# Attention and routed experts on eight cores: 64-row key, value and query projections side by side, and where the row maxima stand among them

## The chip, the cores and the metric

The kernel runs on all 8 cores of one Trainium2 chip, as one launch. The metric is the device time of the slowest core in microseconds (us). The cores don't exchange anything; each computes 256 of the 2048 rows of the output.

## The reference, cut to what matters

```python
xn = layernorm(x)                                  # x: 2048 x 128
q, k, v = split(xn @ w_qkv.T)                      # 16 heads of 64
q = q * cos + rotate_half(q) * sin + fenc          # fenc = fourier @ w_fproj.T + b_fproj
k = k * cos + rotate_half(k) * sin + fenc
attn = softmax(q @ k.T / 8)
out = x + (attn @ v) @ w_out.T + b_out + moe(xn)   # 8 experts, the top 2 of each row
```

`rotate_half` puts the odd elements of a head first, negated, and the even ones behind them. Everything is float32.

## The kernel before, in words

**Tiling.** A core owns 256 query rows (`OWN`) and needs the keys and values of all 2048 rows. The 16 heads are taken as 8 pairs p, one head on partitions 0 to 63 and the other on 64 to 127. A pair has 8 turns, each of two blocks of 128 keys, so there are 64 turns t in all. Projections and scores use a rounded float32 form (`F32R`) in a high part and a low part, and each product is three matmuls (high by high, high by low, low by high).

**What a turn has.** The order is written out by `make_plan` as one list of events, and every engine walks through that list and does its own share of each event:

- `S` t: the scores of turn t, 16 matmuls with 64 rows of weights each, the two heads side by side (`scores`). ScalarE takes the exponential of them. Before `S` t starts, the exponential of turn t-1 must be done.
- `O` t: probabilities times values, float32 matmuls with 64 weight columns each (16 records for two turns). The `O` of turns t-2 and t-1 follow `S` t in the even turns (`values`).
- `mx` p, c, i, h: scores of 128 queries i against the 512 keys of chunk c for head h, one matmul of 64 rows and 512 columns into one slot of the ring, only so that VectorE can take the maximum of each row (684 ns). Heads h = 0 and 1 come as a pair, and TensorE waits until both slots are free before the first. The even turns do i = 0 and the odd ones i = 1. After the eighth, VectorE joins the parts in `mwide`, and `mq` turns that into the subtrahend `mq` that the scores of the next pair of heads use.
- `kk` p, c: the keys of chunk c, three matmuls of 128 rows and 512 columns into one of two `k_bank`s. Then VectorE makes `k_sin` (the bank by `swapped`), the bank by `cos`, and the bank plus `fenc`. Four DMAs on SP's queue move `k_sin` to `k_turn` with its rows reordered. Two turns later, at `kf`, VectorE adds `k_turn` to the bank, ScalarE rounds it to `kh`, and at `kl`, in the even turn behind it, VectorE takes the low part. `kk` of chunk n waits for the `kl` of chunk n-2, which frees the bank.
- `v` g, s: values of two blocks for two pairs of heads, six matmuls of 128 rows and 256 columns, copied out by ScalarE. `qp` p: the queries of a later pair, 12 matmuls. `den` and `pj`: the sums and the output projection of the pair just ended.

**The ring.** `ring` is three banks of PSUM. `mx`, `v`, `qp`, `mq`, `den`, `pj` and a few others take its slots in turn. A fill waits until what was in its slot before has been read (`wait_read`), and the semaphores count the reads of VectorE, of ScalarE and of the `mq` copies.

**The order before** of turns 16 to 23, which repeats every 8 turns up to turn 39 (`kl` 3 stands ahead of the rest in turn 23):

```
16  S  mx(c0,i0)  O O  oc fold kl0          17  S  mx(c0,i1)  kf1  kk2  v
18  S  mx(c1,i0)  O O  den kl1              19  pj pj  S  mx(c1,i1)  kf2  kk3  v
20  S  mx(c2,i0)  O O  kl2                  21  S  mx(c2,i1)  kf3  qp qs  kk0'  v
22  S  mx(c3,i0)  O O  qh                   23  mx(c3,i1)  S  kl3  v  mq  kf0'  ql'  kk1'
```

A prime marks what belongs to the pair after. From turn 41 on an odd turn has two `v` events of one block each, and from turn 53 no keys are left to make. The names that the change touches are `make_plan`, `FIRST_VALUES_AT`, `RING`, `PLACE`, `slot`, and in TensorE's program `fill` with its branches `kk`, `v`, `qp` and `mq`. In the profile all matmuls stand under line L451, the helper `mm`, so they are told apart by their tiles; VectorE's are L944 (maxima), L955 (`mwide`), L911, L912, L917 (the three steps behind `kk`), L924 (`kf`), L930 (`kl`) and L938, L939 (`qp`); ScalarE's are L678 (exponential), L738 (`kf`) and L756 (`mq`).

Of the kernel before, what the change touches and what calls it, by code (L numbers as in the profile page):

```python
# [8 lines left out]
ALU = mybir.AluOpType  # L9
# [4 lines left out]
P = 128  # L14
# [3 lines left out]
DH = 64  # L18
# [16 lines left out]
GROUP = 2  # L35
# [17 lines left out]
          "v": "act", "ct": "dve", "ex": "dve", "den": "dve", "pj": "dve"}  # L53
# [56 lines left out]
FIRST_VALUES_AT = (0, 0, 0, 1, 1, 3, 3, 5)  # L110
# [7 lines left out]
def make_plan():  # L118
# [59 lines left out]
    for t in sorted({*rows, *cols, *full}):  # L178
# [17 lines left out]
        plan[t] = rows.get(t, []) + cols.get(t, []) + full.get(t, [])  # L196
    return plan

# [21 lines left out]
RING = [ev for ev in EVENTS if in_ring(ev)]  # L220
PLACE = {ev: n for n, ev in enumerate(RING)}
# [13 lines left out]
def block_kernel(nc, x_in, w_in, wv_in, wf_in, wo_in, bo_in, wg_in, wd_in, cos_in, sin_in, swapped_in, four_in,  # L235
                 ident_in, tri_in, earlier_in, out):
    with ExitStack() as ctx:
# [78 lines left out]
        filled = sem("ring_filled")  # L316
# [13 lines left out]
        def slot(ev):  # L330
            return scores_at[:, ev[1] % 2, :] if ev[0] == "xt" else ring[PLACE[ev] % RING_SLOTS]
# [117 lines left out]
        def _(pe):  # L449
# [66 lines left out]
            def fill(ev):  # L516
                kind, to = ev[0], slot(ev)
                if in_ring(ev):
                    i = PLACE[ev]
                    if (kind == "mx" and ev[4] == 0 or kind == "pj" and ev[2] == 0) and i + 1 >= RING_SLOTS:  # L520
                        wait_read(pe, RING[i + 1 - RING_SLOTS])
                    if i >= RING_SLOTS:
                        wait_read(pe, RING[i - RING_SLOTS])
# [100 lines left out]
            for ev in EVENTS:  # L624
# [44 lines left out]
        def _(act):  # L669
# [11 lines left out]
            def handle(ev):  # L681
# [64 lines left out]
                elif kind == "qh":  # L746
# [4 lines left out]
                    act.copy(qh[p % QSETS][:, :], q_sum[:, :]).then_inc(q_high_done, 1)  # L751
                elif kind == "mq":
# [37 lines left out]
        def _(dve):  # L790
# [74 lines left out]
            def handle(ev):  # L865
# [59 lines left out]
                elif kind == "kl":  # L925
# [4 lines left out]
                    dve.tensor_tensor(kl[p % 2][:, at], k_banks[n % 2][:, :], kh[p % 2][:, at].bitcast(F32), ALU.subtract).then_inc(k_rest_done, 1)  # L930
                elif kind == "qp":
# [193 lines left out]
```

## Time and profile before

| | |
|---|---|
| median of 3 runs | 278.33 us (277.73 to 278.64) |
| the profiled execution | 278.31 us, span of its slowest core (core 0) 276.5 us |
| spans of the other cores | 271.8 to 274.1 us |
| TensorE busy | 257.0 us, 93% of the span |
| VectorE busy | 214.7 us, 78% |
| GpSimd busy | 175.2 us, 63% |
| ScalarE busy | 138.2 us, 50% |
| longest part of the chain that ended last | TensorE, 72%; VectorE 15% |

The span is the time from the first to the last instruction of a core. A matmul of the table "timeline" begins when its predecessor frees the array, but its recorded length holds its passage through the array too, so records overlap and the distance from one start to the next is what a matmul costs. The granted clock of TensorE is 1.00 from the first sixth of the span on.

### The profile page before, as it was taken

The page shows a single profiled execution, that of the slowest core. Times are in us where ns is not written, and L with a number is a line of the kernel's source. Part 1 is how long each engine was busy: PE and PEld are TensorE (multiplying, and loading weights), DVE is VectorE, ACT ScalarE, POOL GpSimd, SP SyncE. Part 2 cuts the span into 40 slices and gives each one's busy share as a digit, 9 for nine tenths or more (in the row PEclk, how much of TensorE's full clock was granted, in tenths as well). Part 3 has the DMA queues.
Part 4 walks back from the last instruction along what each step waited for, and adds up shares of the span by engine and source line. Part 5 has one row for each costly group of instructions (what it writes and reads, how often), then busy time and mean ns, then how long its engine had stood idle before and what let it go on. Part 6 is the DMA issues. An engine that isn't in the chain of part 4 may idle for free.

```text
span 276.5 us, 6258 instructions; the slowest of 8 cores (271.8 to 276.5 us)
## 1 busy us (share of the span) xinstructions
PE 257.0 (93%) x2369; PEld 190.2 (69%) x2369; DVE 214.7 (78%) x425; ACT 138.2 (50%) x252; POOL 175.2 (63%) x118
## 2 busy tenths in 40 slices
PE   7299888899899999999999999999999999899994
PEld 7275546677578767876787678777776776577463
DVE  0778586798887898789878987898779878569472
ACT  2257557454446455545554555455556454555121
POOL 0204503468859985998599859985898677633810
PEclk9779999999999999999999999999999999999999
DMA  5996003511221121113111221122111115000000
GB/s 128 281 276 223 7 1 80 155 29 34 68 58 33 31 76 43 36 29 72 44 36 34 70 50 28 40 66 49 30 40 38 42 42 172 20 0 2 0 4 19
DMA packets 10573, 17.20 MB, mean 62 GB/s; under 512 B 2502, under 2 KB 4264, under 8 KB 10288
## 3 DMA queue, kind: packets, MB, share of 16 engines
q1 hardware_dynamic: 10544, 16.81, 23.6%
q8 instruction: 19, 0.31, 0.5%
q14 instruction: 10, 0.08, 0.1%
HBM read 9.33 MB, written 0.13 MB: 34 GB/s over the span
## 4 chain that ended last, share of the span: by engine, by line
PE 72%; DVE 15%; issue 5%; DMA 4%; ACT 2%; SPq 1%; DVEq 0%; ACTq 0%
PE ring L451 21%; PE scores_at L451 21%; PE oT L451 20%; PE k_bank L451 9%; DVE mparts L944 5%; DMA probs<-in_x 2%; DMA k_turn<-k_sin 2%; DVE k_bank L924 1%; DVE kl L930 1%; SPq L427 1%; DVE cos L837 1%; DVE probs L821 1%; DVE k_sin L911 1%; ACT v L764 1%; DVE k_bank L912 0%
## 5 line engine op out<-in xcount | busy, mean ns | idle before, releaser
L367 POOL TENSOR_TENSOR sums<-sums,probs 128x1024 f32<-128x1024 f32 x45 | 107.2, 2383 | 26.3 <-ACT probs L678 23.8
L944 DVE TENSOR_REDUCE mparts<-ring 128x1 f32<-128x512 f32 x128 | 82.2, 684 | 25.0 <-PE ring L451 24.4
L678 ACT ACTIVATE probs<-scores_at 128x1024 f32<-128x1024 f32 x64 | 66.1, 1033 | 57.4 <-PE scores_at L451 57.4
L451 PE MATMUL oT<-probs,v 128*64 128x256 f32 x512 | 62.5, 385 | 0.0
L451 PEld LDWEIGHTS oT<-probs,v 128*64 128x64 f32 x512 | 33.8, 136 | 21.0 <-issue 6.6
L451 PE MATMUL scores_at<-qh,kh 64*128 64x256 f32 x256 | 41.9, 322 | 0.8 <-ACT mq L756 0.5
L451 PE MATMUL scores_at<-qh,kl 64*128 64x256 f32 x256 | 36.4, 279 | 0.0
L451 PE MATMUL scores_at<-ql,kh 64*128 64x256 f32 x256 | 36.3, 278 | 0.0
L451 PE MATMUL scores_at<-mq,share 64*128 64x256 f32 x256 | 36.1, 277 | 0.0
L451 PEld LDWEIGHTS scores_at<-qh,kh 64*128 64x128 f32 x256 | 24.3, 184 | 14.6 <-issue 12.0
L738 ACT CAST kh<-k_bank 128x512 fp32r<-128x512 f32 x32 | 18.9, 591 | 28.1 <-DVE k_bank L924 23.5
L451 PE MATMUL ring<-kh,qh 64*128 64x512 f32 x128 | 28.7, 442 | 3.9 <-ACT logits L765 1.7
L367 POOL TENSOR_TENSOR sums<-probs 128x1024 f32<-128x1024 f32 x7 | 16.7, 2390 | 17.0 <-ACT probs L678 17.0
L451 PEld LDWEIGHTS scores_at<-ql,kh 64*128 64x128 f32 x256 | 24.4, 186 | 0.3
L451 PEld LDWEIGHTS scores_at<-mq,share 64*128 64x128 f32 x256 | 24.5, 186 | 0.0
L451 PEld LDWEIGHTS scores_at<-qh,kl 64*128 64x128 f32 x256 | 24.4, 186 | 0.0
L912 DVE TENSOR_TENSOR k_bank<-k_bank,cos 128x512 f32<-128x512 f32 x32 | 22.1, 690 | 1.6 <-PE k_bank L451 1.5
L924 DVE TENSOR_TENSOR k_bank<-k_bank,k_turn 128x512 f32<-128x512 f32 x28 | 19.4, 693 | 3.7 <-DMA k_turn<-k_sin 3.7
L911 DVE TENSOR_TENSOR k_sin<-k_bank,swapped 128x512 f32<-128x512 f32 x28 | 19.2, 684 | 3.3 <-PE k_bank L451 3.3
L917 DVE TENSOR_TENSOR k_bank<-k_bank,fenc 128x512 f32<-128x512 f32 x28 | 19.6, 700 | 1.2
L451 PEld LDWEIGHTS ring<-kh,qh 64*128 64x128 f32 x128 | 12.3, 184 | 11.7 <-DVE mparts L944 6.8
L451 PE MATMUL ring<-wvh,xh 128*128 128x256 f32 (+1 forms) x64 | 19.2, 299 | 1.0 <-DVE mparts L944 0.9
(131 smaller groups left out, 427.7 us busy)
## 6 DMA issues: line engine op xcount, KB each, us to landing
k_turn<-k_sin SPq DMA_DIRECT2D x112, 64.0 KB, 2.1
w_raw<-in_w SPq DMA_DIRECT2D x6, 192.0 KB, 2.7
probs<-in_x SPq DMA_DIRECT2D x4, 256.0 KB, 6.6
cos<-in_cos SPq DMA_DIRECT2D x4, 256.0 KB, 10.7
sin<-in_sin SPq DMA_DIRECT2D x4, 256.0 KB, 11.5
swapped<-in_swapped SPq DMA_DIRECT2D x1, 1024.0 KB, 14.8
swapped<-in_wd SPq DMA_DIRECT2D x1, 1024.0 KB, 5.0
probs<-in_four SPq DMA_DIRECT2D x4, 196.0 KB
```

What stands on the lines that cost most here:

```text
L367: eng.tensor_tensor(to, to if n > 1 else old, new, ALU.add).then_inc(summed, 1)
L427: sp.dma_start(k_turns[n % 2][to:to + DH // 2, :], k_sins[n % 2][DH * h + 1 - half:DH * (h + 1):2, :])\
L451: return pe.matmul(o, l, r, start=start, stop=stop, skip_group_check=True)
L678: act.activation(probs[:, t % SLOTS, :, :, :].rearrange("p a b c -> p (a b c)"), scores_at[:, :, :].rearrange("p a b -> p (a b)"), ACT.Exp ...
L738: act.copy(kh[p % 2][:, CHUNK * c:CHUNK * (c + 1)], k_banks[n % 2][:, :]).then_inc(k_high_done, 1)
L764: act.copy(v[g % 2][:, s, :], to[:, 0:GROUP * P])
L821: ins = dve.tensor_scalar(x[:, b, :], x[:, b, :], mean_var[:, b, 0:1], stats[:, 2, b:b + 1], ALU.subtract, ALU.mult)
L911: dve.tensor_tensor(k_sins[n % 2][:, :], k, swapped[:, at], ALU.mult).then_inc(k_sined, 1)
L912: dve.tensor_tensor(k, k, cos[:, at], ALU.mult).then_inc(k_roped, 1)
L917: dve.tensor_tensor(k, k, fenc[:, at], ALU.add).then_inc(k_fenced, 1)
L924: dve.tensor_tensor(k, k, k_turns[n % 2][:, :], ALU.add).then_inc(k_summed, 1)
L944: dve.tensor_reduce(mparts[:, OWN_BLOCKS * h + i_q, c:c + 1], to[:, :], AX.X, ALU.max).then_inc(emptied["dve"], 1)
```

## The change

1. In turns 3 to 39 that are odd, have keys to make and exactly one `v` of groups 0 to 2, the full-row matmuls of `kk` and `v` are cut in two halves of 64 rows. In the first half (event `ka`) the upper 64 rows of the keys' product stand beside the lower 64 rows of the values'; in the second half (at `kk`) it is the other way round. Each half is 12 matmuls of 64 rows and 256 columns, which make 6 pairs side by side, so that a turn has 12 pairs, against 3 matmuls of 128 rows and 512 columns and 6 of 128 rows and 256 columns before. The second half waits until the first is done (`half_done`).
2. `qp` becomes `qa` (first half, ahead of `S`) and `qr` (second half, behind `S`), and the turned and plain queries get a slot of their own each. `mq` becomes `mr` and `mq`, one slot and one copy for each head.
3. Order of such an odd turn: `pj` if any, `qa`, `S`, `qr`, `kf`, `ka`, `mx`, and then the rest, `kk`, `v`. In turns 7, 15, 23, 31 and 39: `mx`, `S`, `ka`, `mr`, `mq`, the rest with `kf`, `kk`, `v`.
4. In the even turns 8 to 38 `mx` moves from ahead of the two `O` to the end of the turn.
5. `kl` of chunk 3 moves from the odd turn into the even one ahead of it for pairs 1 to 5.
6. `FIRST_VALUES_AT` moves the values of group 0: one `v` each in turns 3, 5 and 7, where turn 3 had two and turn 5 one.
7. The slot of a ring event is no longer its number modulo 3 but the slot whose holder stands earliest in the list of events (`v` of a joint turn stands last in it, though its slot is taken at `ka`).

```diff
-FIRST_VALUES_AT = (0, 0, 0, 1, 1, 3, 3, 5)
+FIRST_VALUES_AT = (0, 0, 0, 1, 1, 3, 5, 7)
+JOINT_FROM, JOINT_GROUPS = 3, (0, 1, 2)
+MAXIMA_LATE_UNTIL = 40
...
-            if c < CHUNKS - 1:
+            if c < CHUNKS - 1 or p < PAIRS - 2:
                 at(full, b + (LEFT_AT, FIRST_LEFT_AT)[p == 1][c], "kl", p, c)
...
         plan[t] = rows.get(t, []) + cols.get(t, []) + full.get(t, [])
+        if t >= JOINT_FROM and t % 2 and joint_values(full.get(t, [])):
+            plan[t] = side_by_side(t, rows[t], cols.get(t, []), full[t], early)
+        elif t % 2 == 0 and TURNS <= t < MAXIMA_LATE_UNTIL:
+            plan[t] = [ev for ev in plan[t] if ev not in maxima] + maxima
     return plan
+def side_by_side(t, rows, cols, full, early):
+
+    values = joint_values(full)
+    keys = next(ev for ev in full if ev[0] == "kk")
+    turned = [ev for ev in full if ev[0] == "mq"]
+    queries = [ev for ev in full if ev[0] == "qp"]
+    rest = [ev for ev in full if ev[0] not in ("v", "kk", "mq", "qp")]
+    maxima = [ev for ev in rows if ev[0] == "mx" and ev not in early]
+    row = [ev for ev in rows if ev not in maxima]
+    for ev in queries:
+        at = row.index(("S", t))
+        row[at:at + 1] = [("qa", ev[1]), ("S", t), ("qr", ev[1]), ev]
+    start = ("ka", *keys[1:], *values[1:])
+    if turned:
+        row = maxima + row + cols + [start, ("mr", turned[0][1]), turned[0]]
+    else:
+        sums = [ev for ev in rest if ev[0] == "kf"]
+        rest = [ev for ev in rest if ev not in sums]
+        row = row + sums + [start] + maxima + cols
+    return row + rest + [keys, values]
...
+def ring_places():
+
+    place, prior = {}, {}
+    held = [None] * RING_SLOTS
+    for ev in ring_order():
+        at = min(range(RING_SLOTS), key=lambda i: (-1 if held[i] is None else EVENTS.index(held[i]), i))
+        place[ev], prior[ev] = at, held[at]
+        held[at] = ev
+    return place, prior
...
+            def keys_and_values(p, c, first):
+
+                _, g, s = JOINT[p, c]
+                k, to = k_banks[(CHUNKS * p + c) % 2], slot(JOINT[p, c])
+                w_k, w_v = slice(P * K, P * (K + 1)), slice(GROUP * P * g, GROUP * P * (g + 1))
+                of_keys, of_values = ROWS if first else ROWS[::-1]
+                high, low = wh[p % 2], wl[p % 2]
+                for j in range(V_BLOCKS[g]):
+                    to_k, to_v = (t[:, OWN * j:OWN * (j + 1)] for t in (k, to))
+                    at = slice(CHUNK * c + OWN * j, CHUNK * c + OWN * (j + 1))
+                    b = slice(P * (V_BLOCKS[g] * s + j), P * (V_BLOCKS[g] * s + j + 1))
+                    for n, (w, x_k, x_v, u) in enumerate(((high, xh, xh, wvh), (high, xl, xh, wvl), (low, xh, xl, wvh))):
+                        start, stop = first and n == 0 and j == 0, not first and n == 2
+                        if first:
+                            mm(to_k, w[of_keys, w_k], x_k[of_keys, at], start, stop)
+                        last_v = mm(to_v, x_v[of_values, b], u[of_values, w_v], start, stop)
+                        if first:
+                            last = last_v
+                        else:
+                            last_k = mm(to_k, w[of_keys, w_k], x_k[of_keys, at], start, stop)
+                if first:
+                    last.then_inc(half_done, 1)
+                else:
+                    last_v.then_inc(filled, 1)
+                    last_k.then_inc(k_filled, 1)
...
+                elif kind == "ka":
+                    _, p, c, g, s = ev
+                    n = CHUNKS * p + c
+                    wait_place(("v", g, s))
+                    if c == 0:
+                        pe.wait_ge(wl_done, p + 1)
+                    wait_low(pe, n - 2)
...
+                    keys_and_values(p, c, True)
+                elif kind == "kk" and ev[1:] in JOINT:
+                    pe.wait_ge(half_done, 1 + HALVES.index(("ka", *ev[1:], *JOINT[ev[1:]][1:])))
+                    keys_and_values(ev[1], ev[2], False)
...
+                elif kind == "qa":
+                    wait_place(("qp", ev[1]))
+                    wait_place(("qr", ev[1]))
+                    pe.wait_ge(wl_done, ev[1] + 1)
+                    query_halves(ev[1], True)
+                elif kind == "qr":
+                    pe.wait_ge(half_done, 1 + HALVES.index(("qa", ev[1])))
+                    query_halves(ev[1], False)
...
+                elif kind == "mr":
+                    p = ev[1]
+                    wait_place(ev)
+                    wait_place(("mq", p))
+                    pe.wait_ge(mwide_ready, p + 1)
```

## Rows read from the trace of the kernel before

**Rows 1.** Windows of 8 turns: length; busy PE, PEld, DVE, ACT, POOL; clock; DMA

```profile
68.06:95.87 27.81, 26.73 (x273) 20.14 (x274) 23.80 (x42) 14.41 (x24) 22.89 (x16) 1.00 0.22 49
...
151.50:179.31 27.81, 27.62 (x278) 20.90 (x280) 23.95 (x42) 14.79 (x25) 22.43 (x15) 1.00 0.20 47
```

**Rows 2.** Timeline of TensorE, turn 17 into 18: start us, length us, what

```profile
105.82 0.40 PE L451 MATMUL ring<-kh,qh 64*128 64x512 f32 x2
...
106.14 0.50 PE L451 MATMUL k_bank<-xh,wh 128*128 128x512 f32 x1
...
106.94 0.28 PE L451 MATMUL ring<-wvh,xh 128*128 128x256 f32 x1
...
107.73 0.39 PE L451 MATMUL scores_at<-qh,kh 64*128 64x256 f32 x2
107.96 0.28 PE L451 MATMUL scores_at<-ql,kh 64*128 64x256 f32 x2
...
108.67 0.28 PE L451 MATMUL scores_at<-mq,share 64*128 64x256 f32 x2
108.91 0.50 PE L451 MATMUL ring<-kh,qh 64*128 64x512 f32 x2
109.34 1.95 PE L451 MATMUL oT<-probs,v 128*64 128x256 f32 x16
```

**Rows 3.** Timeline of VectorE and ScalarE in the same turns

```profile
106.25 1.29 DVE L944 TENSOR_REDUCE mparts<-ring 128x1 f32<-128x512 f32 x2 [0.81 <-PE ring L451]
...
107.46 0.69 DVE L924 TENSOR_TENSOR k_bank<-k_bank,k_turn 128x512 f32<-128x512 f32 x1
...
108.05 0.68 DVE L911 TENSOR_TENSOR k_sin<-k_bank,swapped 128x512 f32<-128x512 f32 x1
...
108.18 0.59 ACT L738 CAST kh<-k_bank 128x512 fp32r<-128x512 f32 x1 [1.13 <-DVE k_bank L924]
```

**Rows 4.** Timeline, turn 7: maxima right behind `O`, and their reading

```profile
69.87 0.50 PE L451 MATMUL ring<-kh,qh 64*128 64x512 f32 x2
...
70.40 1.29 DVE L944 TENSOR_REDUCE mparts<-ring 128x1 f32<-128x512 f32 x2 [0.25 <-PE ring L451]
```

**Rows 5.** Timeline, turns 18 and 19: what follows the sums

```profile
111.63 0.71 PE L451 MATMUL ring<-wo,o_raw 64*128 64x128 f32 x8
111.75 0.18 DVE L985 RECIPROCAL inverse<-ring 128x4 f32<-128x4 f32 x1 [0.49 <-PE ring L451]
111.97 0.69 DVE L930 TENSOR_TENSOR kl<-k_bank,kh 128x512 fp32r<-128x512 f32 x1
```

**Rows 6.** Timeline, turn 15: last maxima, `mwide`, `mq`, keys

```profile
96.83 2.68 DVE L944 TENSOR_REDUCE mparts<-ring 128x1 f32<-128x512 f32 x4
...
97.68 0.50 PE L451 MATMUL ring<-kh,qh 64*128 64x512 f32 x2
...
99.05 0.38 PE L451 MATMUL ring<-wvh,xh 128*128 128x256 f32 x1
...
99.54 0.43 DVE L955 TENSOR_TENSOR mwide<-mlead,mparts 128x256 fp32r<-128x256 f32 x1
...
100.11 0.41 PE L451 MATMUL ring<-minus,mwide 128*128 128x128 f32 x2
...
100.56 0.37 ACT L756 CAST mq<-ring 128x256 fp32r<-128x256 f32 x1 [0.36 <-PE ring L451]
100.62 0.19 PEld L451 LDWEIGHTS k_bank<-xh,wh 128*128 128x128 f32 x1 [0.24 <-DVE kl L930]
```

**Rows 7.** Groups of instructions: busy us, mean ns, idle before; the queries' first product

```profile
L938 DVE TENSOR_TENSOR q_turn<-ring,sin 128x256 f32<-128x256 f32 x8 | 3.3, 416 | 0.1
```

**Rows 8.** Timeline of VectorE, turn 0: `k_sin` and the sum that waits for its DMA

```profile
40.49 0.69 DVE L911 TENSOR_TENSOR k_sin<-k_bank,swapped 128x512 f32<-128x512 f32 x1
...
45.24 0.70 DVE L924 TENSOR_TENSOR k_bank<-k_bank,k_turn 128x512 f32<-128x512 f32 x1 [2.00 <-DMA k_turn<-k_sin]
```

**Rows 9.** Timeline of TensorE, turn 7: `mq` of the first pair

```profile
72.30 0.41 PE L451 MATMUL ring<-minus,mwide 128*128 128x128 f32 x2 [0.98 <-DVE mwide L955]
```

More of the change, by code:

```diff
@@ L52 @@
 READER = {"xt": "act", "rk": "dve", "hd": "dve", "qp": "dve", "fe": "act", "mx": "dve", "mq": "turn",
-          "v": "act", "ct": "dve", "ex": "dve", "den": "dve", "pj": "dve"}
+          "mr": "turn", "qr": "dve", "v": "act", "ct": "dve", "ex": "dve", "den": "dve", "pj": "dve"}
 RING_SLOTS = 3
@@ L196, in make_plan, with joint_values @@
         plan[t] = rows.get(t, []) + cols.get(t, []) + full.get(t, [])
-    return plan
+        if t >= JOINT_FROM and t % 2 and joint_values(full.get(t, [])):
+            plan[t] = side_by_side(t, rows[t], cols.get(t, []), full[t], early)
+        elif t % 2 == 0 and TURNS <= t < MAXIMA_LATE_UNTIL:
+            plan[t] = [ev for ev in plan[t] if ev not in maxima] + maxima
+    return plan
+def joint_values(full):
+    found = [ev for ev in full if ev[0] == "v" and ev[1] in JOINT_GROUPS]
+    return found[0] if len(found) == 1 and any(ev[0] == "kk" for ev in full) else None
+def side_by_side(t, rows, cols, full, early):
[17 more added lines that the diff above has]
+    return row + rest + [keys, values]
 PLAN = make_plan()
@@ L219, with ring_order @@
 FILL = {ev: n for n, ev in enumerate(FILLS)}
-RING = [ev for ev in EVENTS if in_ring(ev)]
-PLACE = {ev: n for n, ev in enumerate(RING)}
+JOINT = {ev[1:3]: ("v", *ev[3:5]) for ev in EVENTS if ev[0] == "ka"}
+HALVES = [ev for ev in EVENTS if ev[0] in ("ka", "qa")]
+HALVED = {ev[1] for ev in EVENTS if ev[0] == "qa"}
+TURNED_BY_HALVES = {ev[1] for ev in EVENTS if ev[0] == "mr"}
+def ring_order():
+    out = []
+    for ev in EVENTS:
+        if ev[0] == "ka":
+            out.append(JOINT[ev[1:3]])
+        elif ev[0] == "qa":
+            out += [("qp", ev[1]), ("qr", ev[1])]
+        elif in_ring(ev) and ev not in out:
+            out.append(ev)
+    return out
+def ring_places():
[6 more added lines that the diff above has]
+    return place, prior
+PLACE, PRIOR = ring_places()
 def is_full(ev):
@@ new lines, in query_halves @@
+            def query_halves(p, first):
+                to, to_turned = slot(("qp", p)), slot(("qr", p))
+                upper, lower = ((to, Q), (to_turned, RQ)) if first else ((to_turned, RQ), (to, Q))
+                high, low = wh[p % 2], wl[p % 2]
+                for n, (w, part) in enumerate(((high, xh), (high, xl), (low, xh))):
+                    for row, (o, f) in zip(ROWS, (upper, lower)):
+                        last = mm(o[:, 0:OWN], w[row, P * f:P * (f + 1)], part[row, 0:OWN], first and n == 0, not first and n == 2)
+                        if not first and n == 2:
+                            last.then_inc(filled, 1)
+                if first:
+                    last.then_inc(half_done, 1)
@@ L518, in fill @@
                 if in_ring(ev):
[L519 to L523, printed above, removed]
+                    if (kind == "mx" and ev[4] == 0 or kind == "pj" and ev[2] == 0):
+                        wait_place((*ev[:-1], 1))
+                    wait_place(ev)
                 if ev == ("xt", 0):
@@ L751, in handle @@
                     act.copy(qh[p % QSETS][:, :], q_sum[:, :]).then_inc(q_high_done, 1)
+                elif kind == "mr" or kind == "mq" and ev[1] in TURNED_BY_HALVES:
+                    p, h = ev[1], kind == "mq"
+                    if p >= 2:
+                        act.wait_ge(scores_done, TURNS * (p - 1))
+                    of_half = mq[p % 2][:, :].rearrange("p (i q) -> p i q", i=OWN_BLOCKS)[:, :, DH * h:DH * (h + 1)]
+                    act.copy(of_half, to[:, 0:P].rearrange("p (i q) -> p i q", i=OWN_BLOCKS)).then_inc(emptied["turn"], 1)
                 elif kind == "mq":
```

30 lines of the change are left out of this document (27 added, 3 removed).

## The prediction

> **What bounds the kernel.** I read the windows first. Turns 8 to 39 are four repeats of one pattern of 8 turns, each 27.81 or 27.82 us long, and in the last three TensorE is busy for 27.6 us of that; VectorE has 23.95, GpSimd 22.4, ScalarE 14.8 [rows 1]. So in these 111 us the end is set by what TensorE does and waits for, and VectorE has 3.9 us to spare in 8 turns, which helps only where its work isn't waited for. The chain of waits says the same: nearly all TensorE, with short pieces of maxima, `kl` and `mwide` in turns 7, 15, 23, 31 and 39.
>
> Then I read the timeline of TensorE by starts. Six steps of two 64-row matmuls from 107.96 to 108.67 are 0.118 us each [rows 2], and six of the full-row 256-column kind fill 106.94 to about 107.65. A 64-row pair costs what one full matmul costs. What costs extra is the change of shape. The maxima at 105.82 need 0.23 and the keys start only at 106.14: 0.09 lost. The keys' 3 x 0.233 = 0.70 take 0.80 to 106.94: 0.10 more. From values to scores it is 107.73 - 107.65 = 0.08, and 107.96 - 107.73 - 0.118 = 0.11 [rows 2]. So each shape change costs about 0.2, and a two-turn block has four: into the projections, out of them, into `O`, out of `O`.
>
> **What the change takes away, in 8 turns.** All four odd turns lose two of these changes: 4 x 0.38 to 0.41, I take 1.6 us. The matmul time of keys and values stays: 12 pairs x 0.118 = 1.4, as 0.70 + 0.70 before. That no 64-row projection is in this trace bounds it from both sides: nothing below 0.107 a pair (256 columns at 2.4 GHz), and 0.236 if the two of a pair ran in turn. I take 0.118, since scores, with a load of weights for every matmul, have it.
>
> It also removes waits. In turn 18 the first maxima should start at 107.73 + 0.11 + 8 x 0.118 = 108.78 and start at 108.91, and `O` comes 0.11 later than the 0.32 that 105.82 to 106.14 shows [rows 2]. They wait for `kh` (ScalarE, 108.18 to 108.77), which waits for `kf` at 107.46, which stood behind the maxima at 106.25 [rows 3]. With `kf` ahead of the maxima and the maxima behind `O` this is gone: 0.24, in two blocks of four, 0.5. In turn 15 the values start at 99.05, end at 99.86, and the keys start at 100.62; `mq` between them is 0.16, so 0.6 was waiting, for `mwide` and then for `kl` [rows 6]. Removed in all: 1.6 + 0.5 + 0.6 = 2.7 us.
>
> **What it adds.** Now the late maxima. Call X the moment when the pair `mx` of an even turn starts, right after `O`. The rows of turn 7 show such a pair: it starts at 69.87 and VectorE begins to read at 70.40, X + 0.53 [rows 4]. A reading is 0.69, the second starts 0.60 after the first, so slot one is free at X + 1.26 and slot two at X + 1.86. TensorE itself is through with the pair at X + 0.33. What comes next decides. I followed the slots through `ring_places` for turns 16 to 23, with the holder that stands earliest in the list giving way:
>
> - Turns 9, 17 and the like: `S`, `ka`, then `mx`. `ka` takes the old slot of `v`. `mx` needs both slots, at X + 1.86, and TensorE gets there at 0.33 + 0.94 + 0.70 = X + 1.97. Covered, by 0.1 us. Cost 0.
> - Turns 11, 19: `pj` comes first, and its second slot is the one of the late maxima's first. Besides, VectorE has `den` and `kl` ahead of the reading: the reciprocal starts 0.12 and `kl` 0.34 after what follows the sums (111.63, 111.75, 111.97) [rows 5], so the reading starts at X + 0.94 and the slot is free at X + 1.67. TensorE waits 1.67 - 0.33 = 1.34.
> - Turns 13, 21: `qa` comes first and `qr` gets that same slot. Wait 1.27 - 0.33 = 0.94. Further on `mx` gets the two slots of the queries, which VectorE reads in two products of 0.42 [rows 7]; with 0.14 for the fill to arrive that is 0.94 after the end of `qr`, where `ka` covers 0.70: 0.24.
> - Turns 15, 23: `mx` of turn 14 and `mx` of turn 15 follow each other, four fills into three slots. Wait 0.94. Then `mwide`: four readings take 2.71 (96.83 to 99.54), and `mq` starts 0.57 after `mwide` does (100.11) [rows 6], so at X + 0.53 + 2.71 + 0.57 = X + 3.81. TensorE has done `mx`, `S`, `ka` by 1.27 + 0.23 + 0.94 + 0.70 = X + 3.14. Wait 0.67. Keys end at X + 4.67, and the scores of the new pair wait for two copies by ScalarE, 0.45 after `mr` begins and between 0.37 (one whole copy [rows 6]) and 0.74 long; I take 0.58 and a wait of 0.2.
>
> Sum: 1.34 + 0.94 + 0.24 + 0.94 + 0.67 + 0.2 = 4.3 us added, 2.7 removed: +1.6 us in 8 turns, four times, +6.4. Before, the same reading was behind `O`, 1.9 us of TensorE's work that needs no slot; that cover is what the change gives up.
>
> **What is late next.** Behind each wait TensorE's whole program stands, so scores, exponentials and sums slip with it. ScalarE and GpSimd have room (14.8 and 22.4 of 29.4 us). `ka` asks for `kl` of chunk n-2 about 0.3 us earlier than `kk` did; VectorE now does `kl` ahead of the maxima, by X + 1.0 at the latest, and `ka` comes at X + 1.27 or later. The wait of `kk` for its own first half is covered by `mx`, 0.23, closely; 0 to 0.1 us. SP's queue keeps its four issues behind each `k_sin`, and only `kf` has moved past them. `k_sin` starts at 40.49, ends at 41.19, and the sum that waited for nothing but its DMAs starts at 45.24: 4.05 us [rows 8]. `kf` comes now at about X + 1.8 in turn 17 and X + 2.2 in turn 19, where I get the landing at X + 1.75 and X + 2.1. It just fits. Once late, `kf` holds the reading of the odd maxima, then `k_sin` of the next chunk, so a delay adds up until VectorE's spare 0.6 us at the next X takes it.
>
> **Turns 3 to 7** have no late maxima. Turn 3 loses one `v` (0.70), two shape changes and a wait for a slot; turn 5 two shape changes; turn 7 takes the `v` into the 0.98 us in which TensorE waited for `mwide` [rows 9], but `kl` of chunk 3 now stands ahead of that, which gives 0.6 back. Gain: bounds 0 and 1.5, I take 1.0, nearer to the sum 0.7 + 0.4 + 0.2 + 0.4 - 0.6 = 1.1. Behind turn 40 nothing changes.
>
> Total: 278.3 + 6.4 - 1.0 = 283.7 us. The profiled execution took 278.31, the median 278.33, so the sum stands against both. The bounds of the terms (0.3 either way on the shape changes, 0.2 on `mq`, 0.4 on `pj`, all times four, and the start) give 282 to 286 for this case.
>
> **Rivals.**
>
> - *The slots are free after all, and the kernel gets faster.* The mechanism is the slot: if `pj`, `qa` and the second `mx` pair found a slot that nobody still reads, the three waits of 1.34 + 0.94 + 0.94 = 3.2 go, and each 8 turns become 1.6 shorter: 278.3 - 6.4 - 1.0 = 270.9. It decides the sign from the point where the waits of 8 turns come to under 3.0 us (2.7 and the start's share). For it speaks that VectorE has 3.9 us to spare; against it the rule of the slots and three slots for four fills. 0.12. With one of the three waits gone it is about 279.9: 0.08, of which half lies within 0.3%.
> - *The DMA chain becomes the bound.* `kf`, `mx`, `k_sin`, then 4.05 for the DMAs: 0.60 + 1.28 + 0.68 + 4.05 = 6.6 us for two turns, where TensorE alone would need 5.8 to 6.7. If landings come 1 to 1.5 us later than in rows 8, turns 9 to 13 of each pattern pay it: 278.3 + 5.4 + 4 x 1.2 = 288.5. For it: margins of 0.05 to 0.1 us; against it: spare time at each X. 0.12.
> - *The halves don't run side by side.* 12 pairs become 2.8 us instead of 1.4, in 19 turns +27: 310. A quarter of that, 7 us, gives 291: it would be so if each of the 15 more matmuls of a joint turn cost something that its neighbour doesn't hide. Against both stand the scores, whose pairs take 0.118 with two loads and two matmuls [rows 2]. 0.02 together. The Trainium skill (TensorEngine Tiling (Array Packing), Instruction Overhead) gives each matmul about 60 cycles of overhead on this chip; by that rule, as an estimate from the page, 15 more matmuls in 19 turns are 15 x 19 x 25 ns = 7 us, the smaller of the two prices. The scores' rows don't show such an overhead where matmuls go in pairs.
>
> The forecast has 0.66. 0.3% (0.8 us) is about what can be told from no change. Faster 0.13, within 0.3% 0.05, slower 0.82. The range that leaves out the faster case, half of the DMA chain's and the 310 is 279.5 to 287.5.
>
> **What would show it.** In the trace after, turns 9 to 13: full-row keys and values gone, the two changes of shape between `S` and the next `S` with them, `ka` at 0.118 a pair. Late maxima with a start-to-start of about 1.3 us to the `qa` or second `mx` behind them, 1.7 to `pj`, each put down to a wait for `mparts` (L944). The four stretches of 8 turns at about 29.4 us. `kf` with little or no idle time put down to DMA. I am wrong if the gap behind the late maxima is 0.33, if a pair takes over 0.13, or if ScalarE or GpSimd is what TensorE waits for.

## The result, and the profile after

The changed kernel takes 288.74 us (median of 4 runs, 288.11 to 289.02), the kernel before 278.49 beside it (4 runs, 277.73 to 278.79): ratio 1.036, interval 1.034 to 1.039, or 10.2 us slower. The direction was forecast, the size was not: 5.4 us were forecast and the range ended at 287.5. The profiled execution took 288.11 us. Ratios and intervals leave out executions in which one die ran at a lower granted clock; the medians count all.

First the cores. Two rows of after, each with its span and mean granted clock:

```profile
core 0: 286.3 us, clock 0.981
...
core 6: 279.4 us, clock 0.998
```

Before, core 0 had a span of 276.5 and core 6 of 271.8. Core 6, whose clock is hardly touched in either, is 7.6 us longer; core 0, which sets the time, 9.8. So there are two losses: one on every core and one that only some pay.

The one on every core first. The window of turns 8 to 15 on core 6 of after, columns as in [rows 1]:

```profile
69.29:99.23 29.94, 26.78 (x346) 21.48 (x344) 24.33 (x42) 15.12 (x25) 22.57 (x16) 1.00 0.20 47
```

29.94 us instead of 27.81, while TensorE is less busy than in the later windows of before, 26.8 against 27.6 [rows 1] (the windows there start one `O` earlier, at that of turn 6, so the first holds turn 7's wait for `mwide`). The added 2.13 are waits. The chain that ended last tells it in shares of the span: on core 6 TensorE falls from 74% to 59% and VectorE rises from 15% to 28%. On core 0 it is more, since DMAs and SP's queue stand on its chain too. Core 0 before and after:

```profile
PE 72%; DVE 15%; issue 5%; DMA 4%; ACT 2%; SPq 1%; DVEq 0%; ACTq 0%
...
PE 44%; DVE 32%; DMA 8%; issue 8%; SPq 5%; ACT 2%; DVEq 0%; ACTq 0%
```

Now TensorE's timeline by starts, core 6 of after, turns 17 to 24. `mx` is `ring<-kh,qh`, `pj` is `ring<-wo,o_raw`, the queries are `ring<-xh,wh`, `mr` is `ring<-minus,mwide`:

```profile
103.14 0.40 PE L514 MATMUL ring<-kh,qh 64*128 64x512 f32 x2
103.37 0.38 PE L514 MATMUL k_bank<-xh,wh 64*128 64x256 f32 x1
...
103.59 0.28 PE L514 MATMUL k_bank<-xl,wh 64*128 64x256 f32 x1
...
105.22 1.95 PE L514 MATMUL oT<-probs,v 128*64 128x256 f32 x16
...
107.51 0.50 PE L514 MATMUL ring<-kh,qh 64*128 64x512 f32 x2
109.19 0.71 PE L514 MATMUL ring<-wo,o_raw 64*128 64x128 f32 x8 [1.18 <-DVE mparts L1098]
...
110.69 0.28 PE L514 MATMUL k_bank<-xh,wh 64*128 64x256 f32 x1
110.70 0.28 PE L514 MATMUL ring<-wvh,xh 64*128 64x256 f32 x1
110.80 0.28 PE L514 MATMUL k_bank<-xl,wh 64*128 64x256 f32 x1
...
113.48 1.95 PE L514 MATMUL oT<-probs,v 128*64 128x256 f32 x16
115.36 0.50 PE L514 MATMUL ring<-kh,qh 64*128 64x512 f32 x2
116.69 0.39 PE L514 MATMUL ring<-xh,wh 64*128 64x256 f32 x2 [0.83 <-DVE mparts L1098]
...
121.51 1.95 PE L514 MATMUL oT<-probs,v 128*64 128x256 f32 x16
123.39 0.50 PE L514 MATMUL ring<-kh,qh 64*128 64x512 f32 x2
124.67 0.49 PE L514 MATMUL ring<-kh,qh 64*128 64x512 f32 x2 [0.78 <-DVE mparts L1098]
127.09 0.41 PE L514 MATMUL ring<-minus,mwide 64*128 64x64 f32 x4 [0.26 <-DVE mwide L1109]
128.10 0.33 PE L514 MATMUL scores_at<-qh,kh 64*128 64x256 f32 x2
```

The halves run side by side: 110.69 and 110.70, then 110.80, so a pair is 0.11 to 0.12 us long. The three waits stand where the prediction put them, each behind late maxima and each put down to `mparts`. The last wait, for `mwide`, is there too. VectorE's side of the first one, same core:

```profile
108.45 1.28 DVE L1098 TENSOR_REDUCE mparts<-ring 128x1 f32<-128x512 f32 x2
109.71 0.70 DVE L1073 TENSOR_TENSOR k_bank<-k_bank,k_turn 128x512 f32<-128x512 f32 x1
```

`pj` starts 0.74 us after the reading does, and one reading takes about 0.69.

The second loss. Core 0 of after in four windows (columns as in [rows 1]; the last but two is the clock):

```profile
78.00:81.00 3.00, 3.00 (x47) 2.29 (x44) 2.97 (x6) 2.00 (x3) 2.29 (x2) 1.00 0.03 7
81.00:84.00 3.00, 1.72 (x28) 1.39 (x26) 2.42 (x5) 0.34 (x2) 2.49 (x2) 1.00 0.39 87
84.00:87.00 3.00, 3.00 (x30) 2.86 (x30) 1.10 (x2) 2.71 (x7) 2.45 (x3) 0.52 0.00 0
87.00:90.00 3.00, 3.00 (x38) 2.43 (x38) 2.97 (x6) 1.61 (x2) 2.50 (x3) 0.92 0.10 24
```

TensorE is busy for 1.72 of 3 us around the wait of `pj` (81 to 84); then the granted clock is 0.52 from 84 to 87 and 0.92 from 87 to 90, which comes to 3.4 us at the lower of its two levels, 1.2 GHz. A pair of 64-row projections costs 0.21 there, as the starts tell:

```profile
84.65 0.41 PE L514 MATMUL k_bank<-xh,wh 64*128 64x256 f32 x1
84.87 0.41 PE L514 MATMUL k_bank<-xl,wh 64*128 64x256 f32 x1
85.08 0.41 PE L514 MATMUL k_bank<-xh,wl 64*128 64x256 f32 x1
```

Core 0 has this twice in turns 8 to 39 (again at 144 to 150), core 5 once. On core 0 the two turns from `O` to `O` around it take 9.80 and 9.76 us instead of 8.27: 3.0 us in all. Before, no core shows it in these turns.

**Where 9.8 us come from on core 0.** `O` of turn 8 starts at 72.88 instead of 75.08 (-2.2; on cores 3 to 7 -1.1 to -1.5, on cores 1 and 2 +0.2 and +1.0). From there to `O` of turn 40 it is 123.14 instead of 111.25: +11.9. That is 4 x 2.13 = 8.5, the clock's 3.0, 0.23 in the block of turn 39, and 0.15 in that of turn 21. The 0.23 is on every core (7.91 instead of 7.68): the maxima of turn 40 are ahead of their `O` again, so one pair more stands between these two `O`. The 0.15 is on core 0 alone, where the reading of the late maxima starts 0.15 later, right behind `kl`. Behind turn 40, +0.1.

By blocks of two turns, each measured from the start of one `O` to the next (turns 16, 18, 20, 22, 24; on core 6 of after 99.26, 105.22, 113.48, 121.51, 129.19), on cores with the clock at full. The four columns are the blocks with turn 17; with turn 19 (`den`, `pj`); with turn 21 (queries); with turn 23 (`mwide`, `mq`):

| | 17 | 19 | 21 | 23 | sum |
|---|---|---|---|---|---|
| before | 6.44 | 7.33 | 6.94 | 7.09 | 27.8 |
| after | 5.96 | 8.27 | 8.03 | 7.68 | 29.94 |

These blocks are the yardstick of the experiments; where one text gives four blocks, they are in this order.

### The profile page after: what moved, and what is told of

It reads as the page before. It is cut to its first block, busy times and chain, and to the rows that moved or that the text cites. A ratio compares the mean times of both kernels' runs of the same rounds, so it can differ in the third digit from the quotient of the medians.

```text
span 286.3 us, 6931 instructions; the slowest of 8 cores (279.3 to 286.3 us)
## 1 busy us (share of the span) xinstructions
PE 255.1 (89%) x2694; PEld 195.6 (68%) x2694; DVE 215.8 (75%) x425; ACT 139.2 (49%) x257; POOL 174.9 (61%) x118
## 4 chain that ended last, share of the span: by engine, by line
PE 44%; DVE 32%; DMA 8%; issue 8%; SPq 5%; ACT 2%; DVEq 0%; ACTq 0%
PE ring L514 16%; PE scores_at L514 12%; DVE mparts L1098 12%; PE oT L514 11%; DMA k_turn<-k_sin 7%; PE k_bank L514 5%; SPq L490 5%; DVE k_sin L1060 4%; DVE k_bank L1073 3%; DVE k_bank L1061 3%; DVE k_bank L1066 2%; DVE kl L1079 2%; DMA probs<-in_x 2%; DVE mwide L1109 1%; DVE cos L986 1%
## 5 line engine op out<-in xcount | busy, mean ns | idle before, releaser
L514 PE MATMUL scores_at<-qh,kh 64*128 64x256 f32 x256 | 39.7, 301 | 0.8 <-issue 0.5
L514 PE MATMUL ring<-kh,qh 64*128 64x512 f32 x128 | 30.4, 469 | 7.7 <-DVE mparts L1098 4.7
L514 PE MATMUL scores_at<-mq,share 64*128 64x256 f32 x256 | 37.2, 280 | 0.0
L514 PE MATMUL scores_at<-ql,kh 64*128 64x256 f32 x256 | 37.2, 280 | 0.0
L514 PE MATMUL ring<-wvh,xh 64*128 64x256 f32 (+2 forms) x102 | 31.2, 306 | 0.8 <-DVE mparts L1098 0.8
L514 PE MATMUL k_bank<-xh,wh 64*128 64x256 f32 (+1 forms) x89 | 29.5, 331 | 1.6 <-DVE xl L1040 1.5
L514 PE MATMUL ring<-wvl,xh 64*128 64x256 f32 (+2 forms) x102 | 29.4, 288 | 0.0
L514 PE MATMUL ring<-wvh,xl 64*128 64x256 f32 (+2 forms) x102 | 29.2, 287 | 0.0
L514 PE MATMUL k_bank<-xl,wh 64*128 64x256 f32 (+1 forms) x89 | 27.5, 309 | 0.0
L514 PE MATMUL k_bank<-xh,wl 64*128 64x256 f32 (+1 forms) x89 | 27.2, 306 | 0.0
```

The source lines that it names most:

```text
L514: return pe.matmul(o, l, r, start=start, stop=stop, skip_group_check=True)
```

## Experiments

Theory A was the prediction's: what TensorE waits for is the reading behind late maxima, and everything else hides. Theory B: with the key sums in front and the projections shortened, VectorE and the DMAs of `k_turn` set the pace. Thirteen kernels ran. The expectations use letters of their own: in those of runs 7 and 8 theory C says that the granted clock falls where TensorE has waited; D (two costs, one for each order), E (the halves or slots cost by themselves) and F (a chain through VectorE sets the blocks) are explained where they stand. Each edit is relative to the changed kernel unless the text says otherwise; the kernel before took 278.8 to 279.0 us in their comparisons.

**1. Even maxima early again.**

```
-MAXIMA_LATE_UNTIL = 40
+MAXIMA_LATE_UNTIL = 0
```

> The changed kernel with the maxima of the even turns back ahead of the two O. Theory A (the reading of the late maxima is waited for, as the reading had O as its cover before): the three waits for mparts behind the late maxima go, 1.3 + 0.95 + 0.95 us in 8 turns, and the 8 turns get shorter than before the change, to 26.2 to 26.8 us; with the 2.2 us that turns 3 to 7 already gained, the kernel takes 270 to 273 us. Theory B (the joint halves or the sums in front of the maxima are what costs, through the chain k_sin, DMA, kf): it stays at 280 us or above.

280.75 us, ratio 1.007 (1.003 to 1.010). As theory B said, it stays above 280. The late maxima cost 8 us here, but without them the kernel is still not faster. Of the waits for `mparts`, that of the queries is gone, and 0.33 of `pj`'s 1.18 and 0.35 of the second maxima's 0.78 are left; `mr`'s wait for `mwide` grows from 0.26 to 0.68, and the last block is 7.57. The best 8 turns are 5.99 + 7.22 + 7.09 + 7.57 = 27.87, up to 29.2 in others, mostly by the block of turn 17, up to 7.3. What holds that one is VectorE's sum, which stands ahead of the odd maxima's reading and waits for its DMAs; core 6:

```profile
75.70 0.70 DVE L1073 TENSOR_TENSOR k_bank<-k_bank,k_turn 128x512 f32<-128x512 f32 x1 [0.89 <-DMA k_turn<-k_sin]
...
82.99 0.70 DVE L1073 TENSOR_TENSOR k_bank<-k_bank,k_turn 128x512 f32<-128x512 f32 x1 [1.47 <-DMA k_turn<-k_sin]
```

In the whole span that sum waits 10.6 to 14.0 us for DMAs, by core, against 3.7 on core 0 before. A in its simple form falls: taking the waits away gave half of what it promised.

**2. The kernel before with late maxima alone.**

```
         plan[t] = rows.get(t, []) + cols.get(t, []) + full.get(t, [])
+        if t % 2 == 0 and TURNS <= t < 40:
+            plan[t] = [ev for ev in plan[t] if ev not in maxima] + maxima
```

> The kernel before with one edit: maxima of the even turns 8 to 38 behind the two O. Theory A: pj waits 1.3 us, the second maxima of turns 15, 23 and so on 0.94, and those of the other odd turns about 0.6 behind S (slot free at X + 1.86, TensorE there at X + 1.27): 4 us added and 0.5 removed in 8 turns, 31 us each, 290 to 293 us. If late maxima cost only together with the halves: 278 to 281 us.

289.47 us, ratio 1.040 (1.030 to 1.049). Blocks 6.32 / 8.57 / 7.21 / 8.14, sum 30.2, where theory A had 31 and at least 290 us: a narrow miss. This one part of the change costs by itself as much as the whole change. It costs it in the blocks with `pj` (+1.24) and with the second maxima and `mwide` (+1.05); the queries' block grows by 0.27 only.

**3. The changed kernel without halves**, so with late maxima and sums in their old place.

```
-JOINT_FROM, JOINT_GROUPS = 3, (0, 1, 2)
+JOINT_FROM, JOINT_GROUPS = 100, (0, 1, 2)
```

> The changed kernel without the halves: full-row keys, values and queries, late maxima, new slots, kl 3 and the values in their new places. Theory A: the halves are worth 1.6 us in 8 turns by the changes of shape, and with them the order ka and kk around the maxima goes, so the maxima of odd turns wait for the late ones' slots: 30.5 to 31.5 us in 8 turns, 289 to 293 us. If the halves cost more than they give: 285 us or less.

287.46 us, ratio 1.032 (1.028 to 1.037), a miss. Blocks 6.32 / 8.57 / 7.21 / 7.83 = 29.93. The halves change the four blocks by -0.36, -0.30, +0.82 and -0.15: nothing in sum, but three blocks gain 0.8 by them and the queries' block loses as much. That block here, core 5:

```profile
116.58 0.50 PE L514 MATMUL ring<-kh,qh 64*128 64x512 f32 x2
...
117.86 0.50 PE L514 MATMUL ring<-kh,qh 64*128 64x512 f32 x2
118.46 0.38 PE L514 MATMUL ring<-xh,wh 128*128 128x256 f32 x1
...
121.92 1.95 PE L514 MATMUL oT<-probs,v 128*64 128x256 f32 x16
```

Behind the late maxima (116.58) come the scores, then the odd maxima (117.86), and only then the queries, so VectorE reads while TensorE works. In the changed kernel `qa` stands ahead of the scores and waits (116.69 in the rows of core 6 above, 0.83 idle), and the odd maxima wait for the queries' slots besides. In turn 23 part of the halves stands behind `mr`, and so behind `mwide`; full rows had filled that wait, and the halves still gain 0.15.

**4. Key sums behind the odd maxima, late maxima kept.**

```
-        row = row + sums + [start] + maxima + cols
+        row = row + [start] + maxima + cols + sums
```

> The changed kernel with the key sums kf behind the odd turns' maxima, as before the change, late maxima kept. Theory A: the three waits stay; what goes is the idle time before kf that is put down to its DMA (1.8 to 2.6 us in 8 turns, of which the chain feels 0.3 to 0.5): 286.5 to 288 us. Theory B: the chain of the DMA was most of the loss: 280 to 283 us.

292.28 us, ratio 1.047 (1.044 to 1.050); blocks 5.96 / 8.26 / 8.27 / 8.25, sum 30.75. Both theories missed. Under late maxima the sum in front is a gain of 0.8 us in 8 turns, in the last two blocks.

**5. Both orders undone, halves kept** (edits 1 and 4 together).

> The changed kernel with both orders undone: maxima of the even turns ahead of the two O, key sums behind the odd turns' maxima; the 64-row halves, the slots, the place of kl 3 and of the values stay. Theory D (two costs, each from its own order: late maxima lose their cover, and sums in front of the maxima make the loop k_sin, four DMAs, kf, two maxima 6.6 us or more long, which late maxima hide and early ones don't): neither cost is left, 8 turns take 26.2 to 27.2 us, and the kernel 270 to 275 us. Theory E (the halves cost by themselves, or the slots): 278 to 281 us, as with the early maxima alone.

289.97 us, ratio 1.040 (1.035 to 1.045): a miss by 9 us or more. Neither late maxima nor sums in front, and no faster than the changed kernel. Blocks 7.17 / 8.02 / 8.48 / 6.65, sum 30.3. One loop, TensorE, VectorE and ScalarE of core 2:

```profile
74.29 0.43 PE L514 MATMUL ring<-kh,qh 64*128 64x512 f32 x2
74.73 1.29 DVE L1098 TENSOR_REDUCE mparts<-ring 128x1 f32<-128x512 f32 x2 [1.36 <-PE ring L514]
...
75.93 0.69 DVE L1073 TENSOR_TENSOR k_bank<-k_bank,k_turn 128x512 f32<-128x512 f32 x1
...
76.66 0.58 ACT L881 CAST kh<-k_bank 128x512 fp32r<-128x512 f32 x1 [1.86 <-DVE k_bank L1073]
...
77.39 0.49 PE L514 MATMUL ring<-kh,qh 64*128 64x512 f32 x2 [0.91 <-ACT kh L881]
```

Odd maxima at 74.29, their reading, the sum, `kh`, and only then the even maxima at 77.39: 3.1 us that TensorE can't shorten. VectorE had been idle for 1.36 us ahead of the reading, as the first halves (0.7 us) stand ahead of the maxima. So a theory of loops: a block is the longest of four things, (a) TensorE's own work, (b) the chain `O`, `S`, odd maxima, their reading, key sum, `kh`, even maxima, (c) the wait for the reading of late maxima, (d) the loop `k_sin`, four DMA issues, key sum. Halves ahead of the odd maxima lengthen (b); sums in front take themselves out of (b) but tie the reading to (d); late maxima cut (b) and (d) off and pay (c).

**6. Scores ahead of `pj` and `qa`**, with late maxima: work that needs no slot goes into (c).

```
-        row[at:at + 1] = [("qa", ev[1]), ("S", t), ("qr", ev[1]), ev]
+        row[at:at + 1] = [("S", t), ("qa", ev[1]), ("qr", ev[1]), ev]
...
-    row = [ev for ev in rows if ev not in maxima]
+    row = sorted((ev for ev in rows if ev not in maxima), key=lambda ev: ev[0] == "pj" and t < MAXIMA_LATE_UNTIL)
```

> The changed kernel with the scores of the turn ahead of pj (turns 11, 19, 27, 35) and ahead of the queries' first half (turns 13, 21, 29, 37), so that 0.94 us of TensorE's work that needs no slot stands between the late maxima and the first fill that wants their slot. Theory A: the wait of pj falls from 1.3 to about 0.4 and that of the queries from 0.95 to 0, with 0.2 back for the second half of the queries, which follows the first at once: 1.7 us in 8 turns, 281 to 283 us. Theory B: no change, 287 us or more.

282.93 us, ratio 1.015 (1.011 to 1.018): 5.8 us back. The time is as forecast, but half of it by another path. Blocks 5.96 / 8.00 / 7.43 / 7.68 = 29.07, so 0.87 in 8 turns where 1.7 were expected, 3.5 in four. Of the 0.82 that the split queries cost, 0.60 was their place ahead of the scores. `pj`'s block gains 0.27 only, as the odd maxima now wait for ScalarE to read `pj`'s slots; core 4:

```profile
108.84 0.71 PE L514 MATMUL ring<-wo,o_raw 64*128 64x128 f32 x8 [0.23 <-DVE mparts L1098]
...
110.78 0.50 PE L514 MATMUL ring<-kh,qh 64*128 64x512 f32 x2 [0.33 <-ACT parts L926]
```

The rest, 2.3, fits the clock: no core shows a fall in turns 8 to 39 any more.

**7. The waits filled with matmuls**: ten ahead of `pj`, seven ahead of `qa` and of the second maxima, each without change of the order. They add into columns of `oT` that nothing reads.

```
+            def keep_busy(n):
+                for _ in range(n):
+                    mm(oT[:, OWN:2 * OWN], share[TOP, 0:P], share[TOP, :], start=False, stop=False)
```

> The changed kernel with 10, 7 and 7 spare matmuls of 64 rows and 256 columns (0.107 us each, into columns of oT's bank that nothing reads) in the three waits behind the late maxima. They fit into the waits, so they move nothing else. If TensorE's granted clock falls because it waits (theory C), the stretches at a lower granted clock go and the slowest core loses 2 to 3 us: 285.5 to 287 us, with 1.00 in all windows. If the clock has another cause, it stays at 288.7 us with falls as before.

286.90 us, ratio 1.027 (1.023 to 1.032). Eight turns take 29.94 to 29.96 nearly everywhere, as after, and core 0 in the windows that fell before:

```profile
81.00:84.00 3.00, 3.00 (x38) 2.74 (x37) 2.19 (x5) 0.56 (x3) 2.00 (x2) 1.00 0.27 58
84.00:87.00 3.00, 3.00 (x51) 2.71 (x47) 2.23 (x4) 2.88 (x7) 2.71 (x3) 1.00 0.01 3
```

No core has a fall of the granted clock in turns 8 to 39. More work gave 1.8 us, which separates the two losses: the waits cost 8.5 us on every core, and the falls of the clock behind them 1.8 us of the median here, 3.0 on core 0 of the profiled execution after. The median gains less, as the slowest core can owe its place to other things: here it is core 3, without a fall in these turns, but with a granted clock of 0.50 to 0.56 from 9 to 18 us.

**8. The same with four more ahead of `mr`.**

```
+                    if p > 1:
+                        keep_busy(4)
                     wait_place(ev)
                     wait_place(("mq", p))
```

> The changed kernel with spare matmuls in all four waits: 10, 7 and 7 as before, and 4 more ahead of mr. Theory C (the granted clock falls where TensorE has waited): again no stretch under 1.00 in turns 8 to 39 on any core, where the changed kernel had three on its eight cores, at 1.4 to 2.2 us each; the time stays at 286 to 287.5 us, and the 8 turns at 29.94 us. If the falls come by chance, there are two to four of them again and the time is 288 to 289 us.

287.21 us, ratio 1.024 (1.017 to 1.032), again 29.94 in 8 turns, and again no fall in these turns. Filling this wait too changed nothing. Chance is an unlikely rival: all 9 falls of after and of runs 2 and 3, and one in run 4, stand behind `pj`'s unfilled wait, 10 in 128 such waits; with the wait filled there is none in 64. At the same rate that would happen in about 0.6% of cases, by my estimate.

**9. DMAs of `k_turn` shared by SP and ScalarE**, on top of edit 1, to shorten (d).

```
-                    for h in range(2):
+                    for h in range(1):
...
+                    for half in range(2):
+                        to = DH + DH // 2 * half
+                        act.dma_start(k_turns[n % 2][to:to + DH // 2, :], k_sins[n % 2][DH + 1 - half:2 * DH:2, :])\
+                           .then_inc(turn_here[n % 2], 16)
```

> The changed kernel with early maxima, sums in front, and the four DMAs of each chunk issued two by SP and two by ScalarE, so that the last leaves about 1.2 us earlier. Theory D: the idle time before kf that is put down to its DMA (3.5 us in 8 turns with one queue) falls to under 1 us, and 8 turns from 28.1 to 29.1 us to 27 to 27.5, 274 to 277 us, less what 1.1 us of issues per chunk costs ScalarE. Theory E: the idle time falls, the kernel stays at 280 us.

310.25 us, ratio 1.117 (1.108 to 1.126). Both expectations missed, and it settles nothing on (d), since ScalarE became the wait. Its wait, and its queue on core 6:

```profile
ACT v L922 <- issue: 34.3, 13, 2.9
```

```profile
84.34 1.38 ACTq L841 DMA_DIRECT2D k_turn<-k_sin  x2
85.77 0.59 ACT L922 COPY v<-ring 128x512 f32<-128x512 f32 x1 [2.77 <-issue]
```

ScalarE waits for `k_sin`, then issues for 1.38 us, and the copy of the values stands behind both.

The theory of loops gives a recipe: keep the even maxima early, put the odd maxima ahead of everything that can wait. Three kernels and a mixture test it. All have late maxima off, keep the gain of turns 3 to 7, and leave the queries' turn in full rows.

**10. Odd maxima first in turns 9 to 39**, `pj` behind the scores, halves elsewhere.

```
+            row = maxima + sorted(row, key=lambda ev: ev[0] == "pj") + sums + [start] + cols
```

> The changed kernel with early maxima in the even turns, and in the odd turns 9 to 39 the maxima ahead of the scores (mx, S, pj, kf, ka, kk, v), queries and their turn's keys and values in full rows. Theory F (in every order the 8 turns are set by the chain S, odd maxima, VectorE's two readings, kf, ScalarE's kh, next maxima, O; ka ahead of the odd maxima makes it 0.7 us longer): with the odd maxima first this chain has 0.9 us to spare, TensorE's own work is the bound again, and the halves' 0.35 us a turn comes through where they stay: 8 turns in 26.3 to 27.2 us, 271 to 276 us in all. If the halves or the slots cost by themselves: 279 us or more.

278.54 us, ratio 0.998 (0.995 to 1.000), a near miss. Blocks 6.19 / 7.73 / 6.94 / 6.63 = 27.5: the first and last are shorter than before, the second 0.4 longer, with `pj` behind the scores. In the first pattern the last block is 7.4 on every core, and 7.7 in run 11, as TensorE waits 1.0 us for `mwide` in turn 15; in run 13 it is gone. The cause is open.

**11. The same order without halves.**

> The same order without the halves (full rows everywhere). Theory F: only the wait for kh of turns 10, 12 and so on (0.24 us in two blocks of four) and the wait for kl and mwide go, the changes of shape stay: 27.2 to 27.8 us in 8 turns, 276 to 278.5 us. Against the run with the maxima first and the halves it gives what the halves are worth: 0.9 to 1.2 us in 8 turns by theory F, 0 if they are worth nothing.

278.41 us, ratio 0.998 (0.995 to 1.001). Blocks 6.24 / 7.59 / 6.94 / 6.85 = 27.6. The time is within the forecast, the worth of the halves is not: in these orders they bring 0.1 in 8 turns, where 0.9 to 1.2 were expected. The first block owes its gain to the order, and only 0.05 to the halves; 0.22 of the last is theirs.

**12. Halves with the order of before** (`S`, maxima, sums, first halves).

```
+        row = row + (sums + [start] + maxima if t < TURNS else maxima + sums + [start]) + cols
```

> The changed kernel with the order of before in the odd turns 9 to 39 (S, mx, kf, then ka and kk one right behind the other), early maxima, queries' turns in full rows. Theory F: blocks with no den stay at 6.4 us, since the chain through VectorE sets them and not TensorE; the second half waits 0.2 us for the first; only turns 15, 23, 31, 39 gain (0.4 us): 8 turns in 27.3 to 27.8 us. If TensorE's work is the bound, each block of halves loses 0.2 us or more: 26.8 us or less.

277.79 us, ratio 0.996 (0.993 to 0.999). Blocks 6.44 / 7.35 / 6.94 / 7.02 = 27.76. The first block is 6.44 with halves and without: TensorE's work became shorter there and the block did not. It is chain (b) that sets it here, not the shape of the projections.

**13. The mixture**: `pj`, `S`, maxima, sums, halves in the turns with `pj`, odd maxima first in the others.

```
+            row = (row + maxima if row[0][0] == "pj" else maxima + row) + sums + [start] + cols
```

> As the run with the maxima first and the halves, but in turns 11, 19, 27, 35 the order pj, S, mx, kf, ka, kk. By the blocks measured one by one (6.19 with the maxima first, 7.35 with pj, S, mx, 6.94 for the queries' turn in full rows, 6.63 with the maxima first and halves in turns 15 and so on) 8 turns take 27.1 us against 27.8 before: 2.7 us less in the four repeats, with the start 1 us more: 275 to 277 us. If the blocks aren't independent (a later kf in one is paid in the next), 27.4 us or more and 277 to 279 us.

276.18 us, ratio 0.987 (0.981 to 0.993), as forecast: faster than both kernels. Blocks 6.19 / 7.35 / 6.94 / 6.64 sum to 27.12, each the better one of runs 10 and 12, and the window on core 5 says the same:

```profile
69.90:97.02 27.12, 26.69 (x325) 21.25 (x323) 23.95 (x42) 15.15 (x26) 22.61 (x15) 1.00 0.22 51
```

## Why the prediction was right in direction and wrong in size

**Right.** A pair of 64-row projections costs 0.118, as the scores' rows had it [rows 2]. The Trainium skill's 60 cycles of overhead for each matmul (TensorEngine Tiling (Array Packing), Instruction Overhead) don't show in the pairs. The waits behind late maxima are of the forecast size, from start to start: `pj` 1.68 (forecast 1.67), queries 1.33 (1.27), second maxima 1.28 (1.27). Odd maxima in turn 17 start 2.00 behind the even ones (1.97). `mr` comes 3.70 behind X (3.81), TensorE is ready for it at 3.28 (3.14), and the scores follow without the wait of 0.2. Added, each less the 0.33 of the pair itself: 1.35 for `pj`, 1.00 for `qa`, 0.25 for the queries' slots, 0.95 for the second maxima and 0.42 for `mwide`, 3.97 for 4.3 forecast. Experiments 2 and 3 show that late maxima alone bring the waits of `pj` and of the second maxima; that of the queries needs `qa` ahead of the scores too, as the prediction had it, and run 6 gives 0.60 of it back.

**Wrong, first term: "removed in all 2.7 us".** The 8 turns grew by 2.13, so with 3.97 added only 1.8 were removed; I walked to 29.4 and it is 29.94, 2.1 us in four patterns. By blocks, 0.48, 0.41, 0.16 and 0.78 were removed, for 0.64, 0.64, 0.40 and 1.00 forecast. Run 3 splits the net change of each block into what the kernel without halves has and what the halves add:

| block | net: forecast, measured | without halves | the halves |
|---|---|---|---|
| 17 | -0.64, -0.48 | -0.12 | -0.36 |
| 19 | +0.70, +0.94 | +1.24 | -0.30 |
| 21 | +0.78, +1.09 | +0.27 | +0.82 |
| 23 | +0.81, +0.59 | +0.74 | -0.15 |

The queries' turn missed most of its gain: 0.40 of shape changes was to come off there, and after the two waits of 1.25 only 0.16 did. Run 1 has that block at 7.09, against 6.94 before, so splitting the queries costs 0.15 without late maxima too. In block 17 the wait for `kh` gives 0.12 and not 0.24. In block 23 the moved `kl` and the slots bring 0.31 (run 2 against run 3), where 0.6 was forecast for `mwide` and `kl`; its net came out better all the same, since the waits there are 0.44 shorter than forecast. In the blocks of turns 17 and 19 the shape changes bring 0.36 and 0.30, near their 0.40. That is so behind late maxima; run 12 shows that with early ones the same halves bring nothing in these two blocks.

**Wrong, second term: the clock.** Every price was taken at the upper level. The slowest core of a program sets its time, and in the changed kernel it fell to 0.52 behind two of the `pj` waits, 3.0 us. Nothing in the working asked what a pause of TensorE does to the work behind it. Runs 7 and 8 show it: fill the waits, and these falls are gone, with 1.5 to 1.8 us of the median.

**The start** was forecast at -1.0; it gave -1.1 to -1.5 on five cores, +0.2 and +1.0 on two, and -2.2 on core 0. The cores differ near the start, among other things in how long their clock is low, so these numbers say no more than "about -1". **The DMA rival** (0.12, 288.5 us) gives nearly the measured time, by a mechanism that isn't the one at work: with late maxima the key sums' idle time for DMAs rose from 3.7 to 9.5 us,

```profile
L1073 DVE TENSOR_TENSOR k_bank<-k_bank,k_turn 128x512 f32<-128x512 f32 x28 | 19.4, 694 | 9.8 <-DMA k_turn<-k_sin 9.5
```

more than "little or no idle time", but TensorE's starts put the added time of a pattern behind `mparts`, `mwide` and the queries' slots. Block 17, where the loop of the DMAs has the least room, is 5.96 with no wait of TensorE in it. Core 0, with DMAs on its chain, has the blocks of core 6 but for the two falls and 0.15. The DMAs hold block 17 in run 1, where nothing decouples them. **The faster rival** (slots free, 270.9) falls with the three waits in the trace. Run 1, where most of these waits are gone, shows what I had not seen: even then `mwide` and loop (d) hold the blocks, and 8 turns don't get 1.6 us shorter.

**Open.** The landings' spread: core 0 of after, `k_sin`, SP's issues, and the sum:

```profile
72.02 0.69 DVE L1060 TENSOR_TENSOR k_sin<-k_bank,swapped 128x512 f32<-128x512 f32 x1 [0.78 <-PE k_bank L514]
...
72.74 3.28 SPq L490 DMA_DIRECT2D k_turn<-k_sin  x4
...
77.63 0.70 DVE L1073 TENSOR_TENSOR k_bank<-k_bank,k_turn 128x512 f32<-128x512 f32 x1 [1.05 <-DMA k_turn<-k_sin]
```

Four issues take 3.28 us here, where most take 0.46 to 0.60 each. The sum comes 5.6 behind `k_sin`, for the 4.05 that I had from one place [rows 8]. What makes single issues 1.2 to 1.9 long, in before more often than after, I have not found.

## What to carry to other kernels

A pair of turns is set by the longest of several loops, so a shorter piece of work pays only where the work is the longest: before shortening it, follow the chain through the reader, the sum and the cast to the next use, and see what the new order puts ahead of its first link. Work that frees a buffer late needs as much slot-free work behind it as the reading takes. A piece that was made cheaper can still lose by its place: the queries' first half, put ahead of the scores, met the slots that were not yet read. And where a change adds pauses to a nearly always busy TensorE, price the granted clock behind them too.

## What the runs showed of the hardware

- On a TensorE that is otherwise busy, a wait of 1.2 us ahead of `pj` was followed, on some cores, by 3.4 us at a granted clock of 0.5, about 0.21 for a pair instead of 0.118, 1.5 us lost. On eight cores and in turns 8 to 39 there were 3 such falls after, 3 each in runs 2 and 3, one in run 4, none before and none in runs 1, 5 to 8 and 10 to 13. Run 9 has 2, in blocks with other waits.
- Spare matmuls in those waits cost nothing in the 8 turns (29.94 with and without), and with them the clock stayed at 1.00 in turns 8 to 39.
- From a pair of 512-column maxima to the second step of the 64-row pairs behind it there are 0.45 us (103.14 to 103.59), 0.1 more than 0.23 + 0.118; in the turn with the queries it is 0.46 (119.42 to 119.88).
- Two DMA issues on ScalarE's queue held it for 1.38 us, with 2.77 of idle time ahead of its next copy.
